# Bias of q, k and v in empty rows of the convolution's products, and the last five steps of an image in another order

## The diff under test

The bias product is gone. Of tap a = 1, whose high inputs use 96 of 128 partitions for either column phase, the product high x high is replaced by two products of 192 columns, one for each column phase of the output: the 32 partitions that have no weights hold constants in the input (`x_u`) and three fp16 parts of the bias in the weights (`w_b`). To that end the columns of q, k, v are laid out by phase (py, px, head, c4) and not (py, head, c4, px); `x_u` gets its other 96 partitions by a transfer inside SBUF for each row of windows (`with_bias_rows`), 2 x 96 KB, for which SyncE waits for `x_hi`. The setup of the bias on GpSimd has eighteen operations where it had nine, the scale of the weights takes the bias' maximum into account, and one small input is not loaded any more. The last five steps of an image are no longer passes of the general step but a `tail` on each engine, with an order of its own, other PSUM banks for c1 and the projections, and the first pair's convolution of the next image inside it.

```diff
 TensorE: the convolution of q, k, v
-                    pe.matmul(y, ones_b[0:96, :], b_parts[0:96, :], start=True, stop=False)
-                    for a in range(4):
...
+                for a in (2, 0, 3, 1):
+                    cols = {0: slice(0, E // 2), 3: slice(E // 2, E)}.get(a, slice(0, E))
+                    for xx, ww in ((x_hi, w_hi), (x_hi, w_lo), (x_lo, w_hi))[a == 1:]:
+                        pe.matmul(y.rearrange("p (t e) -> p t e", t=3)[:, :, cols],
...
+                if s == 0:
+                    pe.wait_ge(loaded_u[r % 2], 32 * (rr0 + r // 2 + 1))
+                for x in range(2):
+                    ins = pe.matmul(y.rearrange("p (n x c) -> p x n c", n=6, x=2)[:, x, :, :],
+                                    x_u[r % 2][:, x, s, :], w_b[:, x, :].rearrange("p (n c) -> p n c", n=6),
+                                    start=False, stop=x == 1)
 SyncE
+            def with_bias_rows(b, r):
+                sp.wait_ge(xhi_done, (b * NROW + r) * 2 + 2)
+                for x in range(2):
+                    rows = slice(32 * x, 32 * x + 96)
+                    sp.dma_start(x_u[r % 2][rows, x, :, :], x_hi[r % 2][rows, :, 1, 0:2 * TS * TS]).then_inc(
+                        loaded_u[r % 2], 16)
 GpSimd, setup
-            for j in range(3):
-                bias_link(pool.tensor_copy(b_tmp[:, :], bst[:, :]))
-                bias_link(pool.tensor_copy(b_parts[32 * j:32 * j + 32, :], b_tmp[32 * j:32 * j + 32, :]))
-                bias_link(pool.tensor_tensor(bst[:, :], bst[:, :], b_tmp[:, :], ALU.subtract))
+            bias_link(pool.tensor_scalar(b_part[0][:, :], bst[:, :], 1.0 / B_STEPS[0], None, ALU.mult))
...
+            pool.wait_ge(w_hi_done, 3)
...
+            for t in x_u:
+                for x in range(2):
+                    rows = slice(96 * (1 - x), 96 * (1 - x) + 32)
+                    bias_link(pool.tensor_copy(t[rows, x, :, :].rearrange("p m t -> p (m t)"),
+                                               vec[rows, BROW:BROW + 1].to_broadcast([32, NPAIR * P])))
 all engines
-            for i in range(HEAD.stop, PAIRS + 5):
+            for i in range(HEAD.stop, PAIRS):
-        split_in = {11: (0,), 15: (1,), 19: (2,), 23: (3,), 27: (4,), 31: (5,), 33: (6,)}
-        low_in = {32: (0, 1, 2, 3), 33: (4, 5), 35: (6, 7, 8)}
+        split_in = {11: (0,), 15: (1,), 19: (2,), 23: (3,), 27: (4,), 31: (5,)}
 VectorE
+            def tail(b, p0, r0, followed):
+                copy_pt(30, p0)
+                normalise(29, p0)
+                if followed:
+                    row_scales(b + 1)
+                    start_scales(b + 1)
+                copy_pt(31, p0)
+                normalise(30, p0)
+                add_rows(6, b, r0)
+                low(b, 0)
+                low(b, 1)
+                normalise(31, p0)
+                if followed:
+                    for r in range(2):
+                        row(r, r0 + NROW)
+                for t in range(2, 6):
+                    low(b, t)
+                add_rows(7, b, r0)
+                for t in range(6, 10):
+                    low(b, t)
+                border(b, BORDER1, 1)
 ScalarE
+            def tail(b, p0, r0, followed):
+                copy_ot(6, p0, r0)
+                act.wait_ge(h_raw, b * RAW1 + RAW1)
+                for u in range(RAW1):
+                    gelu(b, u, hst[u][:, :, :])
+                c1_out(b, 4)
...
+                split(b, 6)
+                c1_out(b, 5)
+                c1_out(b, 6)
...
+                copy_ot(7, p0, r0)
+                c1_out(b, 7)
...
+                c1_out(b, 8)
+                split(b, 7)
+                for t in range(9, T1N):
+                    c1_out(b, t)
 TensorE
+            def tail(b, p0, r0, followed):
+                by_key(30, p0)
+                outputs(29, p0)
+                c1(b, 4)
+                by_key(31, p0)
+                outputs(30, p0)
+                project(6, p0, r0)
+                by_feature(28, p0, r0)
+                by_feature(29, p0, r0)
+                c1(b, 5)
+                outputs(31, p0)
+                c1(b, 6)
+                by_feature(30, p0, r0)
+                by_feature(31, p0, r0)
+                c1(b, 7)
+                project(7, p0, r0)
+                c1(b, 8)
+                c1(b, 9)
+                if followed:
+                    convolve(0, p0 + PAIRS, r0 + NROW, (b + 1) * (NROW // 2), b)
+                c1(b, 10)
```

More of the change, by code:

```diff
@@ L42 @@
 GN_BOUND = float(IMG)
-GQ, BQ, GK, BK, GV, BV, PB, C1B, EVEN, ODD, C2B, EVEN2, ODD2, WIN0, WIN1, GVP, GVP1, BVP, BVP1 = range(19)
-NVEC = 19
+GQ, BQ, GK, BK, GV, BV, PB, C1B, EVEN, ODD, C2B, EVEN2, ODD2, WIN0, WIN1, GVP, GVP1, BVP, BVP1, BROW = range(20)
+NVEC = 20
 T1R = 5
@@ L52, with conv_attention @@
 T2N = G // T2R
-def conv_attention(nc, x_al, x_sh, wqkv, bqkv, bias_t, proj_t, vecs, w1, w2, ident, sel_mean, sel_ones, out):
+def conv_attention(nc, x_al, x_sh, wqkv, bqkv, bias_t, proj_t, vecs, w1, w2, ident, sel_mean, out):
     with ExitStack() as ctx:
@@ L84, in conv_attention @@
         bst = sb("bst", [P, QKV])
-        b_parts = sb("b_parts", [P, QKV], BF16)
-        b_tmp = sb("b_tmp", [P, QKV], BF16)
+        b_part = [sb(f"b_part{j}", [P, QKV], F16) for j in range(3)]
+        b_tmp = sb("b_tmp", [P, QKV])
+        b_max = sb("b_max", [P, 3])
+        w_b = sb("w_b", [P, 2, QKV // 2], F16)
+        x_u = [sb(f"x_u{i}", [P, 2, NPAIR, P], F16) for i in range(2)]
         biasS = sb("biasS", [P, 2, HP * TOK])
@@ L171, in conv_attention @@
         bias_split = sem("bias_split")
+        b_maxed = sem("b_maxed")
+        loaded_u = [sem(f"loaded_u{i}") for i in range(2)]
         c_scaled = sem("c_scaled")
@@ L311, in row, with store @@
                     loaded_xs[r % 2], 16)
+            def with_bias_rows(b, r):
[4 more added lines that the diff above has]
+                        loaded_u[r % 2], 16)
+            def store(b, t):
+                sp.wait_ge(y_ready, b * T2N + (t + 1) + 1)
+                sp.dma_start(out[b, :, 512 * t:512 * (t + 1)], xf[t][:, :]).then_inc(stored, 16)
             def image(b, followed):
-                for r in range(4, NROW):
-                    row(b, r)
+                for r in range(3, 6):
+                    row(b, r + 2)
+                    with_bias_rows(b, r)
                 sp.wait_ge(stored, b * (T2N * 16) + 16)
@@ L322, in image @@
                     load_image(b + 1)
-                    for r in range(4):
+                with_bias_rows(b, 6)
+                with_bias_rows(b, 7)
+                if followed:
+                    for r in range(2):
                         row(b + 1, r)
-                for t in range(T2N):
-                    sp.wait_ge(y_ready, b * T2N + (t + 1) + 1)
-                    sp.dma_start(out[b, :, 512 * t:512 * (t + 1)], xf[t][:, :]).then_inc(stored, 16)
+                    for r in range(2):
+                        with_bias_rows(b + 1, r)
+                        row(b + 1, r + 2)
+                for t in range(5):
+                    store(b, t)
+                if followed:
+                    row(b + 1, 4)
+                    with_bias_rows(b + 1, 2)
+                for t in range(5, T2N):
+                    store(b, t)
             load_image(0)
@@ L333, in _ @@
                 load(dst, src, loaded_consts)
-            for r in range(2, 4):
-                row(0, r)
+            for r in range(2):
+                with_bias_rows(0, r)
+                row(0, r + 2)
+            row(0, 4)
+            with_bias_rows(0, 2)
             images(image)
@@ L523, in border, with copy_pt, normalise, add_rows @@
                 ins.then_inc(h_border, 1)
+            def copy_pt(m, p0):
+                v.wait_ge(ptr_done, p0 + (m + 1))
+                if m >= 2:
+                    v.wait_ge(pv_done, p0 + (m - 1))
+                v.tensor_copy(pt[m % 2][:, :, :], pt_ps[:, :, :]).then_inc(pt_copied, 1)
+            def normalise(m, p0):
+                v.wait_ge(pv_done, p0 + (m + 1))
+                v.reciprocal(rs[m % 2][:, :, :], o_ps[:, :, :, VW - 1]).then_inc(sums_inv, 1)
+                v.wait_ge(sums_inv, p0 + (m + 1))
+                if m >= 4:
+                    v.wait_ge(ot_done, p0 + (m - 3))
+                for par in range(2):
+                    q = slice(64 * par, 64 * par + 64)
+                    ins = v.tensor_tensor(
+                        on[m % 4][q, :, :, :],
+                        o_ps[q, :, :, HD * par:HD * (par + 1)].rearrange("p h w d -> p w h d"),
+                        rs[m % 2][q, :, :].rearrange("p h w -> p w h").unsqueeze(3).to_broadcast(
+                            [64, 2, HP, HD]),
+                        ALU.mult)
+                ins.then_inc(normed, 1)
+            def add_rows(r, b, r0):
+                v.wait_ge(proj_done, r0 + (r + 1))
+                if r == 0:
+                    v.wait_ge(xr_begun, b * 4 + 5)
```

(130 more changed lines are left out.)

174 lines of the change are left out of this document (73 added, 101 removed).

## The program it belongs to

```python
xw = x.reshape(B, C, nH, IMG, nW, IMG).transpose(0, 2, 4, 1, 3, 5).reshape(B * nH * nW, C, IMG, IMG)
q = shuffle_invert(conv3(xw, qw, qb), PD)      # and k, v; conv3 is a 3x3 convolution plus its bias
...
q = ln(q.reshape(B_, E, L).transpose(0, 2, 1), gq, bq)
...
attn = jax.nn.softmax(attn + bias[None], axis=-1)
out = jnp.einsum('bhqk,bhkd->bhqd', attn, v)
...
xr = short_cut + out                            # back to whole images
y = xr + conv3(jax.nn.gelu(conv3(xr, c1w, c1b), approximate=False), c2w, c2b)
x = x + y                                       # x was normalised per channel ahead of all this
```

## Where the time went without the edit

| | |
|---|---|
| time, median of 3 runs | 811.29 us (810.05 to 811.31) |
| the profiled execution's own time, its span | 810.2 us, 808.4 us |
| busy: TensorE, VectorE, ScalarE, GpSimd | 744.3, 657.2, 569.1, 491.9 us |
| chain that ended last: PE, DVE, ACT, issue, POOL | 67%, 12%, 9%, 5%, 5% |
| of it the products of the q, k, v convolution (L1015), its bias product (L1010) | 18%, 2% |
| bias product: operands, count | 96 x 384 bf16, 128 |
| mean granted clock of TensorE, as a share of full speed | 0.993 |

### Its profile

One profiled execution on the slowest core, in us unless ns is written; L12 is line 12 of the kernel. 1 busy time (PEld: TensorE's weight loads), 2 busy tenths in 40 slices (PEclk: granted clock), 3 DMA queues, 4 the chain that ended last, 5 costly groups with the idle time before them and its releaser, 6 DMA issues.

```text
span 808.4 us, 18167 instructions
## 1 busy us (share of the span) xinstructions
PE 744.3 (92%) x5898; PEld 549.4 (68%) x5898; DVE 657.2 (81%) x2150; ACT 569.1 (70%) x1191; POOL 491.9 (61%) x1041
## 2 busy tenths in 40 slices
PE   0469999999899999999899999999999999999988
PEld 0247877777556778877555778777655688787753
DVE  6549889897859899897967989899775989887675
ACT  1399888767367988876547978876737788878630
POOL 6368778741457788763346777874244778886210
PEclk9999999999999999999999999999999999999999
DMA  7112331000013161000101332100101314000002
GB/s 266 59 30 60 96 144 60 2 1 23 38 65 97 33 239 44 18 1 1 59 33 54 110 125 116 60 1 2 56 5 66 98 32 135 2 2 2 2 1 104
DMA packets 17662, 47.32 MB, mean 59 GB/s; under 512 B 2080, under 2 KB 2720, under 8 KB 17568
## 3 DMA queue, kind: packets, MB, share of 16 engines
q1 hardware_dynamic: 17568, 46.15, 16.7%
HBM read 37.76 MB, written 8.39 MB: 57 GB/s over the span
## 4 chain that ended last, share of the span: by engine, by line
PE 67%; DVE 12%; ACT 9%; issue 5%; POOL 5%; DMA 0%; SPq 0%; POOLq 0%; ACTq 0%; DVEq 0%
PE y_ps L1015 18%; PE o_bank L1081 9%; PE s_ps L1056 8%; PE pt_ps L1069 7%; PE y_ps L982 4%; PE s_ps L1097 3%; PE t_ps L1040 3%; PE ox_ps L1138 3%; PE o_bank L1138 3%; PE pt_ps L1138 3%; PE s_ps L1138 3%; PE y_ps L1010 2%; DVE h_lo L505 2%; DVE h_hi L502 2%; ACT qk_n L855 1%
## 5 line engine op out<-in xcount | busy, mean ns | idle before, releaser
L743 POOL TENSOR_TENSOR sc<-sc,mx 128x512 f32<-128x512 f32 x128 | 133.7, 1044 | 59.9 <-DVE mx L568 59.9
L855 ACT ACTIVATE qk_n<-y_ps,ln_nr,ln_rs 128x128 f32<-128x128 f32 x256 | 104.4, 464 | 88.4 <-POOL ln_nr L733 88.2
L1015 PE MATMUL y_ps<-w_hi,x_hi 128*128 128x192 f16 (+1 forms) x512 | 147.2, 287 | 0.0
L1015 PE MATMUL y_ps<-w_hi,x_lo 128*128 128x192 f16 (+1 forms) x512 | 146.9, 287 | 0.0
L1015 PE MATMUL y_ps<-w_lo,x_hi 128*128 128x192 f16 (+1 forms) x512 | 146.7, 287 | 0.0
L541 DVE BATCH_NORM_STATS2 ln_st<-y_ps 128x6 f32<-128x128 f32 x384 | 88.8, 287 | 60.1 <-PE y_ps L1015 58.9
L1081 PE MATMUL o_bank<-v_bd,pt 128*128 128x66 f32 x1024 | 129.1, 269 | 3.9 <-DVE on L589 3.8
L1081 PEld LDWEIGHTS o_bank<-v_bd,pt 128*128 128x128 f32 x1024 | 124.4, 192 | 5.5 <-DVE pt L575 4.7
L730 POOL TENSOR_TENSOR ln_rs<-ln_ve,neg_half 128x3 f32<-128x3 f32 x128 | 113.4, 886 | 10.7
L870 ACT ACTIVATE sc<-sc 128x512 f32<-128x512 f32 x128 | 82.8, 647 | 39.3 <-POOL sc L743 39.3
L863 ACT ACTIVATE v_bd<-y_ps,ln_vs 128x128 f32<-128x128 f32 x256 | 105.2, 475 | 0.0
(11 more groups left out here) (190 smaller groups left out, 1607.7 us busy)
## 6 DMA issues: line engine op xcount, KB each, us to landing
xs<-in_x_sh_dram SPq DMA_DIRECT2D x32, 576.0 KB, 4.4
xst<-in_x_al_dram SPq DMA_DIRECT2D x16, 512.0 KB, 8.2
xf<-in_x_al_dram SPq DMA_DIRECT2D x32, 256.0 KB, 5.2
out_dram<-xf SPq DMA_DIRECT2D x32, 256.0 KB, 2.0
wst<-in_wqkv_dram SPq DMA_DIRECT2D x1, 768.0 KB, 4.2
w1s<-in_w_dram SPq DMA_DIRECT2D x1, 256.0 KB, 8.7
w2s<-in_w_dram SPq DMA_DIRECT2D x1, 256.0 KB, 8.7
biasS<-in_bias_t_dram SPq DMA_DIRECT2D x1, 256.0 KB, 9.6
```

What stands on the lines that cost most here:

```text
L743: pool.tensor_tensor(sc[i % 4][:, :, :, :], sc[i % 4][:, :, :, :], mx[i % 2][:, :, :].unsqueeze(2).to_broadcast([P, HP, TOK, 2]), ALU.subt ...
L855: ins = act.activation(qk_n[j][:, t, :].rearrange("p (h y x) -> p h y x", h=HEADS, y=2), by_head(y_ps[j][:, E * t:E * (t + 1)]), ACT.Identity,
L1015: ins = pe.matmul(y.rearrange("p (t e) -> p t e", t=3)[:, :, cols], xx[r % 2][:, s, a % 2, 2 * TS * (a // 2):2 * TS * (a // 2 + TS)], ww[: ...
```

## Forecast, written ahead of the run

The prediction took TensorE to bound the steady part and summed 811.3 - 17 (bias) - 8 (image ends) + 1 (setup) = 787 us, with 776 to 799 us as the range to hold it 8 times in 10.

## On the chip

Change in run time: -2.7%.

With the change the kernel takes 789.56 us (median of 4 runs, 788.95 to 790.01), against 811.3 us (810.05 to 812.55) for the kernel before on the same chip: the ratio is 0.9732, with a 95% interval of 0.9715 to 0.9748, so it is 21.7 us faster. The forecast was 787 us.

The account below looks back on a forecast made before the run.

Parts of the forecast that it names:

- The bias term: Steady part: 128 bias matmuls of 0.16 us leave TensorE's stream, 20.5 us, of which 17 us counted after new short waits.
- VectorE as the next bound: Steady part: VectorE goes from 17.9 to about 18.6 us of 20, so some gain becomes new short waits.
- The image ends: At each of four image ends, earlier last-row addition and next image's first convolution in the gap win 2 us: 8 us.
- The idle part: At an image's end TensorE is idle 3.0 us of 20, part of about 5 us lost per end.
- The clock part: At an image's end the granted clock of 0.91 costs 1.8 us, part of about 5 us lost per end.
- The setup: GpSimd's bias work at the start grows from nine to eighteen operations, 4 to 5 us more; 1 us of delay counted.
- The copies landing late: Copies queued behind loads and stores cost 1 us at each of 32 rows of windows: 823 us, held unlikely; slower 0.04.
- three steps of 4.3 us: First product needing a copy stands about three steps of some 4.3 us behind the conversion releasing it, so late copies unlikely.

## Afterwards

### Why the prediction was right, and where its terms were off

**The main cause.** The bias matmul of 384 columns ahead of each pair's convolution left TensorE's stream, and TensorE is what the steady part hangs on. The bias part alone, which is the new convolution with its copies, column layout and setup, and the old order of the last five steps, made the kernel 13.5 us faster (798.07 against 811.62 us). Putting one useless product of 384 columns back ahead of each pair, with all else changed, cost 15.5 us and gave back the old pace: twelve pairs of an image's middle (from the ninth to the twenty-first) take 53.3 us before, 51.9 us after and 53.3 us again with that product. The rest of the gain is the new order of the last five steps: with that order alone the kernel was 6.9 us faster (804.68 us).

**The bias term: counted 17 us, measured 13.5 to 15.5.** The mechanism was right and the size too large. The prediction priced each bias matmul at 0.16 us, 20.5 us for 128, and took 3.5 off for new waits, on the ground that VectorE would be nearly full. The price nearly holds where TensorE alone is in the chain of waits: there four pairs take 17.34 us before and 16.74 us after, 0.15 a pair. Over the twelve middle pairs it was 0.12 a pair, and over a whole image (first to last pair, 135.5 to 132.3 us) 0.10. What came off was not a wait for VectorE in that steady part, as the run with less work for VectorE below shows. It came off ahead of and behind it, where TensorE has waits that grow when its work shrinks. The waits of TensorE's transposes for ScalarE's masked keys, in the whole of the kernel before (us in total, times, longest):

```profile
PE t_ps L1040 <- ACT k_m L843: 10.3, 10, 1.7
```

In the kernel after:

```profile
PE t_ps L1171 <- ACT k_m L919: 13.7, 15, 1.9
```

With the useless product of 384 columns put back, the same waits come to 10.2 us again. So these 3.4 us of growth account for most of what 128 pairs at 0.15 us (19.2 us) lack to the measured 15.5 us.

The trace allows the price to be read start to start, in TensorE's timeline of the kernel before (start us, modelled us, which overlap):

```profile
283.83 0.33 PE L1010 MATMUL y_ps<-b_parts,ones_b 96*128 96x384 bf16 x1
284.00 0.25 PE L1015 MATMUL y_ps<-w_hi,x_hi 128*128 128x192 f16 x1
284.08 0.24 PE L1015 MATMUL y_ps<-w_lo,x_hi 128*128 128x192 f16 x1
...
284.24 0.33 PE L1015 MATMUL y_ps<-w_hi,x_hi 128*128 128x384 f16 x1
284.41 0.33 PE L1015 MATMUL y_ps<-w_lo,x_hi 128*128 128x384 f16 x1
```

In the kernel after, the last full product and the two phase products:

```profile
283.00 0.33 PE L1095 MATMUL y_ps<-w_hi,x_lo 128*128 128x384 f16 x1
283.16 0.33 PE L1102 MATMUL y_ps<-w_b,x_u 128*128 128x192 f16 x2
```

A product of 384 columns starts 0.16 to 0.17 us before its successor, one of 192 columns 0.08 us; the two phase products stand in the chain with 0.17 us. So the bf16 product over 96 partitions cost as much as an fp16 one over 128, and the two phase products cost what the one they replaced did. The Trainium skill, in "TensorE: Matmul & The Clock Gate", section "Wait — 56ns, not 53.3ns?", states columns over 2.4 GHz plus about 2.5 ns from start to start; as an estimate from it, 384 columns take 162.5 ns, and the trace agrees with its 0.16 to 0.17 us.

**VectorE as the next bound: forecast about 18.6 us of 20, measured 18.68, and it does not bind.** With the statistics of v left out, some 30 us less work on VectorE, the kernel gained 4.4 us only. With the two phase products left out, TensorE's stream lost another 21.8 us and the time 5.4 us (four runs from 782.28 to 789.00 us). The chain of the steady part then ran through GpSimd, and eight pairs there took 33.3 us instead of 33.5 us: the change had nearly reached the next bound, which by the chain is a loop through GpSimd and not a full VectorE.

**The image ends: counted 8 us, measured 6.9, for a reason of which half was wrong.** The prediction added two losses at each end, 3.0 us of idle TensorE and 1.8 us by the lower granted clock, and counted 2 of these 4.8 us. The idle part holds: between two images, TensorE's idle time fell from 4.94 us (new convolution, old order) to 2.95 us (new convolution, new order) at equal busy time and equal clock; the last addition came 4.0 us sooner after the last pair. With VectorE's old place for the last division and the last rows, and the rest of the new order, the kernel took 803.61 us, 14 us more, so VectorE's order is needed; whether it would be enough by itself was not run. The clock part fell: with the new convolution and the old order the clock between the images was 1.00 instead of 0.97, and the stretch was shorter by only 0.8 us (55.6 to 54.8), which is what the five bias matmuls in it are worth in the new order (53.6 to 52.8). So the lower clock cost little or nothing there, at the most 0.8 us: what TensorE did faster it then waited longer for. The last image's end gained 1.0 us, not 2. That 8 came so near to 6.9 is in part luck, as it was a round share of a sum with a term that did not count.

**The setup: counted 1 us.** GpSimd's eighteen operations end at 24.95 us, where the nine ended at 19.61, late enough to hold up the next step: the one that releases the first image's scales begins at 25.04 instead of 24.21 us, 0.8 us later. The shift of the first pair's scores came 0.7 us later. In the traces of all six experiments it came 1.5 to 2.3 us later than in the kernel before, also with the old setup (56.7 against 55.2 us), and there the granted clock was 0.50 to 0.54 between 42 and 45 us, where the kernel before had 1.00 and the kernel after 0.64. So a difference of this size at the start is not tied to the setup.

**The copies landing late, the way to 823 us: did not come.** The prediction feared that copies which land late would give back up to 32 us. The copies inside SBUF took 2.3 us from issue to landing at the median and 4.7 at most, and TensorE's waits show none that ended with one. They go in pieces of 256 bytes, and the packets under 512 B rose from 2080 to 27664, which no run here shows as a loss. The prediction put three steps of 4.3 us, 13 us, between release and use; it is less. In the trace a row's first phase product begins some 10 us after the issue of its copies in the middle of an image, and 6.0 to 6.3 us after it for the first row of each image.

### What to carry to other kernels

A small helper product in the stream of the engine that a loop hangs on costs nearly its full columns each time (0.15 of 0.16 us here); spare rows of a product that runs anyway can carry a constant, here at no cost in that engine's stream. Price it start to start, multiply it only by the steps in which that engine leads the chain, and look for how near the next loop is, which shows in no busy share: here the chain went over to GpSimd at 84% busy, while VectorE at 93% was not what held the steps. A lower clock or an idle gap on an engine counts only where that engine is the one waited for; two such losses in one stretch are not to be added before it is known which of them the stretch would keep.

### What the runs showed of the hardware

The same splits take very different times. VectorE's timeline of the kernel after at an image's end (start us, us, engine, line):

```profile
382.36 0.39 DVE L535 TENSOR_SCALAR h_hi<-hst,up 128x325 f16<-128x325 f32 x1
382.78 0.56 DVE L538 SCALAR_TENSOR_TENSOR h_lo<-hst,up,h_hi 128x325 f16<-128x325 f32 x1
...
384.93 1.28 DVE L535 TENSOR_SCALAR h_hi<-hst,up 128x325 f16<-128x325 f32 x1
386.25 1.33 DVE L538 SCALAR_TENSOR_TENSOR h_lo<-hst,up,h_hi 128x325 f16<-128x325 f32 x1
```

GpSimd's there:

```profile
383.38 5.21 POOL L779 TENSOR_TENSOR x_lo<-xnf,x_hi 128x512 f16<-128x512 f32 x4 [1.52 <-ACT x_hi L866]
```

While GpSimd works on its four subtractions (383.38 to 388.59), a split's two operations take 1.28 and 1.33 us instead of 0.39 and 0.56. The Trainium skill, in "GPSIMD Engine Reference", section "Key points", says that GpSimd shares its SBUF interfaces with VectorE and contends with VectorE instructions in a 2-port perf mode or with two SBUF inputs. The second operation of a split has two such inputs, and for it the trace agrees; in which mode the first runs the trace does not show. That the overlap is the cause was read from the trace and not isolated by a run. It is one of the things that still make up an image's end: the eight splits behind the last division take 11.3 us there by the chain. Between two images VectorE is busy for 40.34 us in the new order and 39.05 us in the old one, each with the new convolution, so the new order itself seems to have put more of the splits beside GpSimd's work.

The granted clock fell in some image ends and not in others of the same kernel: in the kernel with VectorE's six splits ahead of the last division it went to about half (0.50 to 0.53) in three of four ends and stayed at 1.00 in the second, with the same stall of 3.1 us in TensorE ahead of it in all four. What decides that is open.
